# Transformer layer on eight cores: the first half of x is loaded ahead of the query and key weights

### What is the reference?

```python
qkv = x @ W_qkv.T
q, k, v = jnp.split(qkv, 3, axis=-1)
scores = einsum('bhqd,bhkd->bhqk', split(q), split(k)) / math.sqrt(D_HEAD)
attn = softmax(where(causal_mask, scores, -inf))
x = _layernorm(x + merge(attn @ split(v)) @ W_proj.T)
gate, up = x @ (w_gate / 127).T, x @ (w_up / 127).T
x = _layernorm(x + (silu(gate) * up) @ (w_down / 127).T)
```

### What was edited?

The load of `x_t[0]` is issued first, that of the query and key weights second. VectorE takes the maximum of `x_t[0]` first and that of the weights second. Both count up the same semaphore, so TensorE waits for two counts, not one, ahead of the spread of the weights' maximum.

```diff
@@ block.sync
+            sp.dma_start(x_t[0][:], x_half[0]).then_inc(x_loaded[0], 16)
             sp.dma_start(wqkv[:, :, 0:2 * D], w_qkv[:, :, 0:2 * D]).then_inc(wqk_loaded, 16)
-            sp.dma_start(x_t[0][:], x_half[0]).then_inc(x_loaded[0], 16)
             sp.dma_start(x_t[1][:, 0], x_half[1][:, 0]).then_inc(x_loaded_first, 16)
@@ block.vector
+            dve.wait_ge(x_loaded[0], 16)
+            dve.tensor_reduce(maxima_in[:, X_MAX.start:X_MAX.start + 1], x_t[0][:], AX.XY, ALU.max,
+                              apply_absolute_value=True).then_inc(maxima_done, 1)
             dve.wait_ge(wqk_loaded, 16)
             dve.tensor_reduce(maxima_in[:, W_MAX:W_MAX + 1], wqkv[:, :, 0:2 * D], AX.XY, ALU.max,
-                              apply_absolute_value=True).then_inc(maxima_done, 1)
-            dve.wait_ge(x_loaded[0], 16)
-            dve.tensor_reduce(maxima_in[:, X_MAX.start:X_MAX.start + 1], x_t[0][:], AX.XY, ALU.max,
                               apply_absolute_value=True).then_inc(maxima_done, 1)
@@ block.tensor, queries_or_keys
                     if (c, m, b, kc) == (0, 0, 1, 0):
-                        pe.wait_ge(maxima_done, 1)
+                        pe.wait_ge(maxima_done, 2)
                         spread_maxima([W_MAX])
```

### What does the profiler show before the change?

The page is one execution under the profiler, slowest core; times in us unless marked ns, Lnnn a source line. Parts: engine busy times, 40 slices in busy tenths (PEclk is TensorE's granted clock), DMA queues, the critical chain, the costliest instruction groups (busy, mean ns, idle before and its releaser), DMA issues.

```text
span 189.6 us, 3923 instructions; the slowest of 8 cores (188.0 to 189.6 us)
## 1 busy us (share of the span) xinstructions
PE 171.8 (91%) x1518; PEld 80.9 (43%) x1518; DVE 141.7 (75%) x224; ACT 106.8 (56%) x224; POOL 81.1 (43%) x144
## 2 busy tenths in 40 slices
PE   7599889997999989898999999999999999998980
PEld 2253256454432333352224342323243454786860
DVE  3347368798999999989999969686692066796672
ACT  3006622318687484935779676988778565235340
POOL 7600071441553531306492125554716623279751
PEclk9999999999999999999999999999999999999996
DMA  3950344854353003002920000000000001000111
GB/s 104 252 194 3 86 143 108 349 181 147 104 111 120 3 0 104 12 0 30 175 49 0 3 0 2 5 0 0 1 3 3 3 0 54 5 0 0 59 55 55
DMA packets 8253, 11.97 MB, mean 63 GB/s; under 512 B 812, under 2 KB 5676, under 8 KB 8108
## 3 DMA queue, kind: packets, MB, share of 16 engines
q1 hardware_dynamic: 7804, 10.55, 17.4%
q0 software_dynamic: 432, 1.18, 3.7%
HBM read 8.65 MB, written 4.19 MB: 68 GB/s over the span
## 4 chain that ended last, share of the span: by engine, by line
PE 65%; DVE 15%; ACT 6%; POOL 4%; DMA 4%; issue 4%; POOLq 0%; SPq 0%; DVEq 0%
PE ps L1436 16%; DVE row_max L1099 8%; PE ps L1294 8%; PE ps L1416 6%; PE ps L1491 6%; PE ps L1369 6%; ACT probs L943 5%; DMA x_t<-in_x_t 4%; PE ps L1536 4%; PE ps L1409 3%; PE ps L1455 3%; PE ps L1375 3%; DVE row_max L1095 3%; POOL all_parts L835 2%; PE ps L1341 2%
## 5 line engine op out<-in xcount | busy, mean ns | idle before, releaser
L1099 DVE TENSOR_REDUCE row_max<-ps 128x2 f32<-128x1024 f32 (+1 forms) x64 | 71.1, 1148 | 10.9 <-PE ps L1375 6.0
L943 ACT ACTIVATE probs<-ps 128x512 f32<-128x512 f32 (+1 forms) x104 | 51.5, 573 | 15.3 <-PE ps L1416 14.9
L1436 PE MATMUL ps<-probs,v_ones 128*32 128x512 f32 (+3 forms) x432 | 41.8, 462 | 0.3
L1369 PE MATMUL ps<-stack 64*128 64x512 f16 (+3 forms) x192 | 34.6, 328 | 2.8 <-DVE row_max L1099 1.3
L939 ACT ACTIVATE probs<-ps 128x512 f32<-128x512 f32 (+1 forms) x56 | 26.6, 527 | 13.8 <-PE ps L1409 13.6
L771 POOL TENSOR_SCALAR_AFFINE_SELECT probs<-probs 128x512 f32<-128x512 f32 x32 | 20.2, 635 | 31.3 <-ACT probs L943 25.4
L1416 PE MATMUL ps<-stack 64*128 64x512 f16 (+1 forms) x104 | 26.5, 368 | 3.3 <-ACT probs L943 2.6
L1375 PE MATMUL ps<-above_parts,ident_parts 64*128 64x128 bf16 x256 | 18.2, 216 | 0.0
L1369 PEld LDWEIGHTS ps<-stack 64*128 64x128 f16 x192 | 9.8, 93 | 19.1 <-issue 8.4
L1294 PE MATMUL ps<-x_t,wqkv 128*128 128x512 f32 x32 | 15.7, 608 | 2.0 <-DMA x_t<-in_x_t 2.0
L1095 DVE TENSOR_REDUCE row_max<-ps 128x4 f32<-128x1024 f32 (+1 forms) x16 | 15.1, 951 | 2.9 <-PE ps L1375 2.8
(11 more groups left out here) (132 smaller groups left out, 256.6 us busy)
## 6 DMA issues: line engine op xcount, KB each, us to landing
stack<-qk_rows SPq DMA_DIRECT2D x12, 256.0 KB, 3.7
qk_rows<-all_parts SPq DMA_DIRECT2D x9, 256.0 KB
x_rows<-in_x_rows SPq DMA_DIRECT2D x1, 1024.0 KB, 8.0
out_x<-x_t SPq DMA_DIRECT2D x4, 256.0 KB, 2.1
qk_rows<-spare_rows SPq DMA_DIRECT2D x3, 256.0 KB
wqkv<-in_w_qkv SPq DMA_DIRECT2D x1, 512.0 KB, 5.3
x_t<-in_x_t SPq DMA_DIRECT2D x1, 512.0 KB, 7.7
x_t<-in_x_t SPq DMA_DIRECT2D x2, 256.0 KB, 7.9
```

Source lines behind the costliest of these rows:

```text
L943: act.activation(tile[:, j, 0:w], ps[:, 4 + use % BANKS, 0:w], ACT.Exp, scale=scale_of_exp).then_inc(exp_done, 1)
L1099: dve.tensor_reduce(maxima[:, half, :, p, column], banks[:, :, 0:w], AX.X, ALU.max).then_inc(free_of(step), 1)
L1369: last_of_bank.append(pe.matmul(ps[:, pair_bank(step, i), c0:c0 + w], stack[g][rows, c, Q, p, tile_cols(qt % TILES)], stack[g][rows, half, ...
L1436: last = pe.matmul(ps[32 * j:32 * j + 32, O_BANK, c0:c0 + w * P], v_ones[:, kt, g * HG + j, :], probs[slot_count[n, s] % RING][:, j, 0:w * ...
```

### How long did it take before?

| | |
|---|---|
| time, median of 3 runs | 191.42 us (191.4 to 191.5) |
| the profiled execution's own time | 191.37 us |
| its span, slowest core (core 5) | 189.6 us |
| spans of the eight cores | 188.0 to 189.6 us |
| granted TensorE clock, mean, dies 0 and 1 | 0.997, 0.991 |
| busy: TensorE, VectorE, ScalarE, GpSimd | 91%, 75%, 56%, 43% |
| share of the chain that ended last: loads of x | 4% |
| issue of the query and key weights, core 5 | at 0.80 us, 0.68 us long |
| last warm-up matmul ends, core 5 | 7.38 us |

### What did the forecast say?

The prediction took the kernel to be bound, where the change acts, by its loads, the chain of waits going through the landing of x. Its terms summed to 0 of the path: 191.4 us, likeliest unchanged, range 190.6 to 192.2 us.

### Did it help?

Run time stayed within half a per cent, down by 0.15%.

| | before | after |
|---|---|---|
| time, median of 20 executions | 191.43 us | 191.03 us |
| ratio to before, 95% interval | | 0.9985 [0.9978, 0.9991] |
| span of a core, mean over cores and executions | 188.79 us (78 executions) | 188.56 us (32 executions) |
| span of the slowest core, mean over executions | 189.59 us | 189.28 us |

The account below looks back on a forecast made before the run.

Parts of the forecast that it names:

- The later of two landings starts the work: First matmul on real data: starts at the later landing of x's first half and query/key weights, whichever load goes first.
- The sum on that landing is zero: Start of the kernel, later landing: no byte added or removed, so 0 of the path, give or take the eight cores' loads.
- The first landing was expected near 6 us: Loads at the start: after the change x should land near 6 us and the weights near 9.3.
- Each shift reaches the end almost whole: Slowest core's landing: a shift of 0.5 us is easily had, either way, and reaches the kernel's end almost whole.
- No new wait from the order of the maxima: VectorE's last maximum, done near 10.5 us; TensorE asks one matmul sooner, at the first spread, some 0.7 us later.
- The way named for a faster end: Loads at the start: x in longer rows gets through the crowded start more quickly, about 190.8 us; faster by over 0.2%: 0.36.

### Why the prediction came out as it did

The prediction said 191.4 us, most likely unchanged, with 190.6 to 192.2 as its range, and gave faster, unchanged (within 0.2%) and slower almost the same chance, unchanged even the least. The time was 191.03 us, inside the range and on the faster side; the ratio, 0.15% faster, lies within the 0.2%, and the two medians, 0.21% apart, at its edge. The step that the sum rests on missed. That the forecast came close all the same is due to the size of what it left out, 0.3 us where the range is 0.8 to either side, and not to the sum.

**The later of two landings starts the work: right.** TensorE needs the first half of x and the query and key weights; in both kernels its first matmul on data follows the later of the two, or the end of the 19 warm-up matmuls that it runs until then.

**The sum on that landing is zero: this is the step that failed.** It counted bytes, which don't change, and read the issue of x as 0.56 us, its length in second place; how long the first issue takes was not a term at all. The queue moves nothing until the first issue has ended: the first packet came 0.7 us or more after that end before, and 0.6 us or more after it in the kernel after. The weights, 256 rows of 2 KB, took 0.68 us to issue; x, 128 rows of 4 KB, takes 0.38 us in first place. That is 0.30 us earlier for all that follows, and each core had moved 0.22 MB in place of 0.08 by 3.0 us. The later landing came at 7.78 us in place of 8.24 (mean of the eight cores of one execution each; 8.00 in a second execution after). The first landing was expected near 6 us, where that of the weights had been on core 5; that of x came there at 4.70 (mean over the cores 4.75, against 5.75 of the weights before).

**The main cause of the 0.29 us is that the first issue is shorter and the transfers start 0.30 us earlier, and this was shown from both sides.** With x first but its issue put off by 0.30 us, so that it ended when that of the weights used to, the kernel took 1.0001 times the time before. With the weights still first but laid out in 128 rows of 4 KB, so that their issue took 0.38 us too, it took 0.9983 times. A delay of 0.15 us left about half of the mean gain. Per core the size fits: the two delays moved the mean span from 188.56 us to 188.68 and 188.87 (standard errors 0.06 and 0.05), about 1 us for each microsecond of delay.

**Each shift reaches the end almost whole: right.** The typical core gained 0.23 us of the 0.30 (standard error 0.03). What is missing may have gone where the landing was no longer the last thing waited for. In the profiled execution after, the weights were there at 7.56, 7.53 and 7.56 us on cores 2, 5 and 7, but the 19 warm-up matmuls ran until 8.10, 8.56 and 8.37 us, and the first matmul started at 7.94, 8.39 and 8.21. In that of the kernel before, only core 1 lost more than 0.1 us in this way (x there at 7.48, first matmul at 7.76). How much of the gain it takes over many executions was not measured.

**No new wait from the order of the maxima: right.** The first spread of a maximum over the partitions, which now waits for both, came 1.82 us after the first matmul on the slowest core after (10.40 and 8.58), its maximum having ended at 9.78, and 1.79 us after it on the slowest core before (11.17 and 9.38). With the loads swapped and the maxima left as they were the ratio was 0.9989, nearly the same.

**The way named for a faster end, that x in longer rows gets through the crowded start better, was close to the cause but not it.** It put the gain into the transfer; it lies in front of it, in the issue. The same long rows, sent 0.30 us later, gained nothing: the first landing still came at 5.11 us, against 5.75 of the weights before (means over the cores of one execution each), but the later one, which starts the work, at 8.26, against 8.24.

**What stays open.** Two runs don't fit a rule that looks at the first issue alone. The weights in two loads of 128 rows had the short issue and the early traffic (1.60 MB by 8.5 us, as after), and a mean span 0.13 us longer than before. Half of the sixteen parts of x had landed 0.44 us earlier than before (6.89 us against 7.33), but the last one no earlier (8.20 against 8.21), and TensorE waits for the last; why the parts ended so far apart is not known. And x first in 256 rows of 2 KB had the long issue and the mean span of before (188.75 us), but its slowest core was 0.35 us earlier, which gave a ratio of 0.9982 [0.9969, 0.9995]; with the weights first and x in the same rows this was not seen (0.9994). Those two differ only in the order, of the loads and of the maxima, with issues of the same length, and lie apart by 0.16 us in the mean span (standard error 0.07), so with all rows of 2 KB the order may count for something. With x in rows of 4 KB and the first issue ending at 1.48 us in both, the two orders came out alike (188.87 us with x first, 188.79 with the weights first). How far the cores of one execution lie apart is a part of the metric that the start of the traffic doesn't explain.

### What carries over to other kernels?

Where a kernel begins by waiting for its loads, the issue of the first load is on the path: give that place to a load with few rows, or lay the data out so that it has few, and read the length of that first issue in the trace. Then look at the landing that the work waits for: two short loads in place of one long one made the first issue as short and gained nothing (1.0004); in its profile the last part of the other load came no earlier. A change worth a few tenths of a microsecond in a program of eight cores is judged by the mean span of all cores over many executions, not by one profile. And a start that is made earlier is worth having only as far as whatever else ends there, here the warm-up, is earlier too.

### What did the runs show of the hardware?

- First in the queue, the length of an issue went by rows and not by bytes: 128 rows took 0.38 us with 2 KB in each (256 KB) as with 4 KB (512 KB); 256 rows of 2 KB (512 KB) took 0.68 to 0.69 us, for the weights as for x. In second place it depended on what was ahead as well: x in 128 rows took 0.55 to 0.57 us behind 256 rows and 0.41 behind 128; 256 rows took 0.57 to 0.59 us behind 256 rows and 0.68 behind 128. The page "DMA: Bandwidth & Descriptors" of the Trainium skill, in its section "Anatomy of one DMA — SWDGE (gpsimd) path", calls descriptor generation small and says that "You can emit a lot of descriptors before the incremental cost shows up". That is said of loads issued by GpSimd, and none is here; on SyncE's queue 128 rows more cost 0.30 us at the first issue, and the measurement decides.
- The page "DMA: Bandwidth & Descriptors" of the Trainium skill, under "Specifications", gives about 0.6 us to the first byte for loads issued by SyncE. Counted from the end of the issue, the traces after agree: the first issue ended at 1.18 us, and on six of eight cores packets moved between 1.75 and 2.00 us; before, it ended at 1.48 us, and none moved on any core before 2.20 us, 0.7 us or more behind it.
- TensorE began a little sooner behind the weights than behind x. Where it had nothing else to wait for, its first matmul started 0.02 us after VectorE had seen the later landing when that was the weights' (8.58 and 8.56 us, core 6 after), and 0.11 us after it when it was that of x (9.38 and 9.27 us, core 5 before). TensorE's wait for the weights stands ahead of its wait for x in both; why this makes the difference is not shown, and the spans are too coarse for it.
- The 19 warm-up matmuls, the same instructions each time, took 5.57 us in one place (x put off by 0.30 us, core 5) and 7.19 us in another (after, core 5); in one execution of the kernel before they took 5.69 us on core 7 and 7.14 on core 0. So the time at which TensorE is free for real work differs by about 1.5 us between cores as between executions.
